# Stacked attention operands written from SBUF to SBUF instead of by way of DRAM, in a fused 32-sequence, two-layer kernel

## The chip, the cores and the metric

The kernel runs on one core of one Trainium2 chip, in one launch for all 32 sequences. The metric is the device time of that launch in microseconds (us).

## The reference, cut to what matters

The input is x of 32 sequences x 256 positions x 128 channels. Four blocks follow each other, each added to its input:

1. attention with 16 heads of 8 dimensions on a layer norm of x, with biases, and q and k rotated (rope);
2. a second, causal attention of the same shape without rope or biases, on another layer norm, then a mixture of 8 experts of which the top 2 count;
3. a state-space scan (Mamba, 256 inner channels, 16 states);
4. a mixture of 16 experts of which the top 4 count.

For the change only the two attentions matter. In each, for every head, the scores are the dot products of the 8 numbers of q with the 8 numbers of k:

```
att = einsum('bhqd,bhkd->bhqk', q, k) / sqrt(hd)
att = softmax(where(causal, att, -inf), axis=-1)
```

## The kernel before, in words

The 32 sequences are taken two at a time, as 16 pairs of 512 columns (T). A loop runs over the pairs as a software pipeline: `together(a, b)` does, on every engine, the attentions of pair `a` (called front) interleaved by hand with the experts and the scan of pair `b`, the pair before (called back). So there are 17 steps, of which 16 hold a front. Each engine has a fixed order of its own, written in its `together`, and engines meet on semaphores only.

Each front holds two attention stages, a = 0 and a = 1. A stage goes like this:

- TensorE makes q and k with the 128 output channels on the partitions: channel 8h + d of partition 8h + d is dimension d of head h. For a = 0 VectorE rotates them (`rope`).
- Each of q and k is split into three bf16 parts, whose sum is the float32 value: ScalarE writes the first (`first_parts`, L1346), VectorE the rest (L899, L901), ScalarE the second part (L1354), GpSimd the third (`third_parts`, L1593). They stand in `parts[:, w, i, :]` (w = 0 for q, 1 for k), each 128 partitions x 512 columns of bf16, 128 KB.
- For the scores every head needs its q and k with (part, dimension) on the partitions: 9 pairs of parts x 8 dimensions = 72 rows (KS), for all 16 heads along the free axis. These are `qs` and `ks`, each row 16 heads x 512 columns = 16 KB. Row block (i, j) holds q's part i in `qs` and k's part j in `ks`, so that one matmul of 72 rows sums all products of parts.
- SP issues the transfers that turn one layout into the other, in `front`. It writes each part to DRAM (`part_dram`, L416), some parts twice, 10 transfers of 128 KB. After all ten have landed (`copied`) it reads `qs` and `ks` back from there: 8 transfers of 16 rows (256 KB) and 2 of 8 rows (128 KB), L425.
- TensorE waits for all of them (`stacked`) and makes the scores a first time, only for their row maxima (`max_pass`, L511 the mask and L513 the scores). VectorE reduces them (`maximum`, L923). The maxima are turned (`max_turn`, L524) and split into two bf16 parts in `mparts`, which is a piece of `parts` (L1360, L932).
- SP writes these to DRAM (`max_dram`, L436), waits (`max_copied`), and reads them into rows 72 and 73 of `qs` (L439). There is one such pair of transfers for each stage and sequence. The second making of the scores (`scores`, L536 the mask, L538 and L544) uses 74 rows and so has the maximum subtracted. Exponent, values and projection follow.

TensorE is in order: in a = 0 its first `max_pass` stands ahead of the last two of the eight experts' down projections of the pair before (`down0`, L641), in a = 1 right behind the last step of the scan, ahead of `project_out` (L699). VectorE's `maximum` stands in the same places; in a = 1 the scan's last chunks (L1089, L1098) stand ahead of it and `finish_y` (L1120) behind the first two.

Of the kernel before, what the change touches and what calls it, by code (L numbers as in the profile page):

```python
# [28 lines left out]
BF16 = mybir.dt.bfloat16  # L29
# [3 lines left out]
C = 128  # L33
H = 16
HD = C // H
S = 256
NSEQ = 2
T = NSEQ * S
# [107 lines left out]
]  # L146

STEPS_DVE_A, STEPS_DVE_B, STEPS_ACT = 16, 40, 2
PARTS_AT = {0: ((0, 1), (2, 3), (4, 5)), 1: ((0, 3), (1,), (2,))}
PART_DMAS = sum(len(at) for parts_at in PARTS_AT.values() for at in parts_at)  # L150
STACK_AT = {0: (0, 1, 2, 4, 4), 1: (0, 2, 1, 0, 2)}
STACK_DMAS = sum(len(at) for at in STACK_AT.values())
W_READY = 15

# [25 lines left out]
def build_program(nc, inp, out, pairs):  # L182
# [4 lines left out]
    with ctx:  # L187
# [6 lines left out]
        def signal(name, per):  # L194
            return Signal(sem(name), per)
# [82 lines left out]
        gT = dtin[0:E1, :]  # L278


        part_dram = nc.dram_tensor("part_scratch", (2, 2 * NPART, HD, H, T), BF16, kind="Internal").ap()
        max_dram = nc.dram_tensor("max_scratch", (2, H, T), BF16, kind="Internal").ap()


        ps_sc = ctx.enter_context(nc.psum_tensor("ps_sc", [P, 2, 2 * T], F32))
        ps_am = ctx.enter_context(nc.psum_tensor("ps_am", [P, T], F32))
        ps_bc = ctx.enter_context(nc.psum_tensor("ps_bc", [P, 2 * T], F32))
# [2 lines left out]
        def ring(name, bufs, uses, quiet=(), kept=()):  # L290
# [33 lines left out]
        p1_ready = signal("p1_ready", 4)  # L324
        rest_ready = signal("rest_ready", 2)
        p2_ready, p3_ready = signal("p2_ready", 4), signal("p3_ready", 4)
        parts_out = signal("parts_out", 2 * PART_DMAS * 16)
        stacked = signal("stacked", 2 * STACK_DMAS * 16)
        m1_ready = signal("m1_ready", 4)
        max_out = signal("max_out", 4 * 16)  # L330
        max_in = [signal(f"max_in{s}", 2 * 16) for s in range(NSEQ)]
        xbias_ready = signal("xbias_ready", 1)
        acc0_ready = signal("acc0_ready", 1)
        xf_ready, xfl_ready, logits_ready = signal("xf_ready", 1), signal("xfl_ready", 1), signal("logits_ready", 1)
# [14 lines left out]
        dve_b = Steps(sem("dve_b"), STEPS_DVE_B)  # L349
        act_steps = Steps(sem("act_steps"), STEPS_ACT)  # L350

        raw_w1, raw_gu = da, (dbu, hst)
        W_RAW = [
            (raw_w1[:].rearrange("p a b -> p (a b)"), inp["w1"]),
            (raw_gu[0][:].rearrange("p a (e n) -> p (a e) n", n=2 * F1),
             inp["gate_up"][0:E1 // 2].rearrange("e h n -> h e n")),
# [4 lines left out]
        ]  # L361
        W_REST = [
            (ks[KS:KM, :, :], inp["ones"]),
            (wq[:, :], inp["wqT"]), (wqs[:, :], inp["wqsT"]), (wk[:, :], inp["wkT"]), (wks[:, :], inp["wksT"]),
            (wv[:, :], inp["wvT"]), (wo[:, :], inp["woT"]), (qk_bias[:, :], inp["qk_bias"]),
            (bv[:, :], inp["bv"]), (bo[:, :], inp["bo"]), (cos[:, :], inp["cos"]), (sin[:, :], inp["sin"]),
            (c_attn[:, :], inp["c_attn"]), (c_proj[:, :], inp["c_proj"]),
            (ln1[:, :], inp["ln1"]), (ln2[:, :], inp["ln2"]), (ln_g[:, :], inp["ln_g"]), (ln_b[:, :], inp["ln_b"]),
            (router0[:, :], inp["router0"]), (router1[:, :], inp["router1T"]),
            (w2[:, :, :], inp["w2"].rearrange("(k p) c -> p k c", p=P)),  # L370
# [19 lines left out]
        @block.sync  # L390
        def _(sp):
            for dst, src in W_RAW + W_REST:
                sp.dma_start(dst, src).then_inc(w_load, 16)

            def counted(*marks):

                for _, value in marks:
                    sp.lower_val(value)
                return marks

            def front(it, load_next):

                split = counted(*(part.at(it, 2 * a + w + 1) for a in range(2)
                                  for part in (p1_ready, p2_ready, p3_ready) for w in range(2)))
                copied = counted(*(parts_out.at(it, 16 * PART_DMAS * (a + 1)) for a in range(2)))

                maxima = counted(*(sc.released(it, ("mT", a, s)) for a in range(2) for s in range(NSEQ)))
                max_copied = counted(*(max_out.at(it, 16 * (n + 1)) for n in range(2 * NSEQ)))

                xin_read = counted(norm_a.at(it, 1), xbias_ready.at(it, 1))  # L410
                for a in range(2):
                    for i in range(NPART):
                        for w in range(2):
                            sp.wait_ge(*split[(a * NPART + i) * 2 + w])
                            for at in PARTS_AT[w][i]:
                                sp.dma_start(part_dram[w, at].rearrange("d h t -> h d t"), parts[:, w, i, :])\  # L416
                                  .then_inc(parts_out.sem, 16)
                    sp.wait_ge(*copied[a])
                    for n in range(len(STACK_AT[0])):

                        rows = slice(2 * n * HD, min(2 * (n + 1) * HD, KS))
                        blocks = (rows.stop - rows.start) // HD
                        for w, dst in enumerate((qs, ks)):
                            at = STACK_AT[w][n]
                            sp.dma_start(dst[rows, :, :].rearrange("r h t -> r (h t)"),  # L425
                                         part_dram[w, at:at + blocks].rearrange("b d h t -> (b d) (h t)"))\
                              .then_inc(stacked.sem, 16)
                    if a == 0 and load_next:
                        for mark in xin_read:
                            sp.wait_ge(*mark)  # L430
                        sp.dma_start(xin[:, :, :], x_dram[it + 1]).then_inc(x_loaded.sem, 16)
                    for s in range(NSEQ):

                        cols = slice(s * S, (s + 1) * S)
                        sp.wait_ge(*maxima[NSEQ * a + s])
                        sp.dma_start(max_dram[:, :, cols].rearrange("i h t -> h i t"), mparts[:, :, cols])\  # L436
                          .then_inc(max_out.sem, 16)
                        sp.wait_ge(*max_copied[NSEQ * a + s])
                        sp.dma_start(qs[KS:KM, :, cols], max_dram[:, :, cols]).then_inc(max_in[s].sem, 16)  # L439

            def back(it):

                finished, = counted(acc_added.at(it, E1))
                sp.wait_ge(*finished)
                sp.dma_start(out_dram[it], acc[:, :, :]).then_inc(out_stored.sem, 16)

            sp.dma_start(xin[:, :, :], x_dram[0]).then_inc(x_loaded.sem, 16)
            front(0, True)
            front(1, True)
            back(0)  # L450
            with sp.Fori(1, pairs - 2) as it:
                front(it + 1, True)
                back(it)
            front(pairs - 1, False)
            back(pairs - 2)
            back(pairs - 1)
            sp.wait_ge(*out_stored.at(pairs, 0))
# [3 lines left out]
        def _(pe):  # L461
# [65 lines left out]
            def scores(it, a, s, g):  # L527

                use = ("st", a, s, g)
                dst = sc.buf(use)  # L530
                pe.wait_ge(*sc.emptied(it, use))
                if g == 0:
                    pe.wait_ge(*max_in[s].at(it, 16 * (a + 1)))
                for j in range(2):
                    h, s0 = 2 * g + j, s * S
                    mm(dst[:, j * S:j * S + P], identb[:, :], mask_kq[:, :],  # L536
                       start=True, stop=False, skip_group_check=True)
                    mm(dst[:, j * S:(j + 1) * S], ks[0:KM, h, s0:s0 + P], qs[0:KM, h, s0:s0 + S],  # L538
                       start=False, stop=True, skip_group_check=True)
                for j in range(2):  # L540
                    h, s0 = 2 * g + j, s * S + P
                    cols = dst[:, 2 * S + j * P:2 * S + (j + 1) * P]
                    mm(cols, identb[:, :], mask_kq[:, :], start=True, stop=False)
                    last = mm(cols, ks[0:KM, h, s0:s0 + P], qs[0:KM, h, s0:s0 + P], start=False, stop=True)  # L544
                last.then_inc(sc.sem_full(use), 1)
# [294 lines left out]
        def _(dve):  # L840
# [350 lines left out]
            V.tensor_copy(mask_kq[:, :], tmp[:, P:2 * P]).then_inc(w_ready, 1)  # L1191
            V.tensor_copy(identb[:, :], ident[:, :]).then_inc(w_ready, 1)
            V.tensor_copy(pick[:, :], tmp[0:NPART * 2 * NS, 2 * P:2 * P + 2 * NS]).then_inc(w_ready, 1)
            V.memset(vaug[:, :, :], 1.0).then_inc(w_ready, 1)
            V.memset(upad[:, :, 0:NC - 1], 0.0).then_inc(w_ready, 1)
            V.memset(minus_half[:, :], -0.5).then_inc(w_ready, 1)
# [131 lines left out]
        def _(act):  # L1328
# [7 lines left out]

            def first_parts(it, a):

                act.wait_ge(*parts_out.at(it, 16 * PART_DMAS * a))
                for k, (which, src) in enumerate((("q", qf), ("k", kf))):  # L1340
                    if a == 0:
                        act.wait_ge(*qk_ready.at(it, k + 1))
                    else:
                        act.wait_ge(*sc.filled(it, (which, 1)))
                        src = sc.buf((which, 1))[:, 0:T]
                    A(parts[:, k, 0, :], src, ACT.Copy).then_inc(p1_ready.sem, 1)  # L1346
# [416 lines left out]
```

## Time and profile before

| | |
|---|---|
| time, median of 3 runs | 5480.86 us (5476.05 to 5482.09) |
| time of the profiled execution | 5473.56 us |
| span of the profiled execution | 5471.8 us |
| DVE (VectorE) busy | 3749.5 us (69%) |
| PE (TensorE) busy | 3395.4 us (62%) |
| ACT (ScalarE) busy | 1955.7 us (36%) |
| POOL (GpSimd) busy | 1838.2 us (34%) |
| DMA queue of SP | 135.06 MB, 16.4% of 16 engines' span |

A share is busy time over the whole span. The stages take turns in being limited by different engines, so the shares alone say little; the waits inside a stage say more. A release in brackets behind a row names what ended the idle time before the instruction.

### The profile page before, as it was taken

Reading aid. Unit: us, or ns where it says so; the run is one execution under the profiler, and the core shown is the slowest. Engines: PE = TensorE matmul, PEld = TensorE weight load, DVE = VectorE, ACT = ScalarE, POOL = GpSimd, SP = SyncE. Lnnn points to the kernel's source line nnn. Section 1 sums busy time; section 2 is a strip of 40 time slices with the busy share of each in tenths; the row PEclk is TensorE's granted clock in tenths of the full one; section 3 lists DMA queues with packets and bytes.
Section 4 is the critical chain, followed back from the end, with each engine's and each line's share of the span. In section 5 each row is a group of like instructions: output and inputs, shape, how many; then the busy total and the mean of one; then the engine's idle time right before and its main releaser. Section 6 shows DMA issues by size and latency. Waiting matters only on the chain.

```text
span 5471.8 us, 65683 instructions
## 1 busy us (share of the span) xinstructions
PE 3395.4 (62%) x21952; PEld 2389.8 (44%) x21952; DVE 3749.5 (69%) x6063; ACT 1955.7 (36%) x3475; POOL 1838.2 (34%) x900
## 2 busy tenths in 40 slices
PE   3566747576474765748576485775748667475744
PEld 2444526354362543526354262543526445263523
DVE  2367585876858667586775858667586675858757
ACT  1233334434234342334333244342343333344332
POOL 0033152432425233162431525324162331524334
PEclk8776768677686776869677686776868777687766
DMA  3211212012121021211012120121210112110100
GB/s 83 37 21 28 32 28 31 6 24 32 28 32 26 6 30 28 32 28 25 9 28 32 28 32 17 14 31 28 32 28 13 20 28 32 27 31 11 19 2 2
DMA packets 86662, 139.75 MB, mean 26 GB/s; under 512 B 14714, under 2 KB 80402, under 8 KB 81554
## 3 DMA queue, kind: packets, MB, share of 16 engines
q1 hardware_dynamic: 86292, 135.06, 16.4%
q8 instruction: 202, 3.31, 0.3%
q14 instruction: 168, 1.38, 0.1%
HBM read 87.83 MB, written 47.19 MB: 25 GB/s over the span
## 4 chain that ended last, share of the span: by engine, by line
PE 32%; issue 28%; DVE 16%; POOL 11%; DMA 8%; ACT 4%; SPq 2%; POOLq 0%; DVEq 0%; ACTq 0%
DMA sb_ks<-part_scratch 7%; PE ps_bb L736 5%; PE ps_sc L513 3%; POOL sb_dbu L1635 3%; POOL sb_y L1649 3%; PE ps_sc L511 3%; PE ps_am L563 3%; DVE sb_hst L1089 2%; PE ps_bc L712 2%; PE ps_bc L713 2%; PE ps_bc L714 2%; POOL sb_parts L1593 2%; DVE sb_xn L860 2%; POOL sb_y L1647 1%; SPq L425 1%
## 5 line engine op out<-in xcount | busy, mean ns | idle before, releaser
L1089 DVE TENSOR_TENSOR_SCAN sb_hst<-sb_da,sb_dbu 128x1024 f32<-128x1024 f32 x256 | 844.9, 3301 | 87.1 <-POOL sb_dbu L1635 87.1
L511 PE MATMUL ps_sc<-sb_mask_qk,sb_identb 128*128 128x128 bf16 x2048 | 484.0, 289 | 544.2 <-DMA sb_ks<-part_scratch 458.1
L1649 POOL TENSOR_TENSOR sb_y<-sb_y,sb_hst 128x1024 f32<-128x1024 f32 x224 | 653.6, 2921 | 403.8 <-DVE sb_hst L1098 403.8
L923 DVE TENSOR_REDUCE sb_mx<-ps_sc 128x4 f32<-128x1024 f32 (+1 forms) x384 | 462.2, 1220 | 444.9 <-PE ps_sc L513 438.7
L1603 POOL TENSOR_TENSOR sb_acc<-sb_acc,sb_y 128x512 f32<-128x512 f32 x256 | 334.4, 1306 | 1218.4 <-ACT sb_y L1495 1218.4
L1635 POOL TENSOR_TENSOR sb_dbu<-sb_brow,sb_u 128x1024 f32<-128x1024 f32 x128 | 429.3, 3354 | 559.1 <-DVE sb_u L1104 559.1
L511 PEld LDWEIGHTS ps_sc<-sb_mask_qk,sb_identb 128*128 128x128 bf16 x2048 | 275.0, 136 | 631.0 <-DMA sb_ks<-part_scratch 382.7
L1366 ACT ACTIVATE sb_tmp<-ps_sc 128x768 f32<-128x768 f32 x512 | 409.2, 808 | 363.9 <-PE ps_sc L544 360.2
L513 PE MATMUL ps_sc<-sb_ks,sb_qs 72*128 72x256 bf16 (+1 forms) x2048 | 504.0, 334 | 0.0
L1461 ACT ACTIVATE sb_da<-sb_dt,sb_decay 128x510 f32<-128x510 f32 x512 | 339.5, 713 | 317.1 <-DVE sb_hst L1089 316.3
L674 PE MATMUL ps_bc<-sb_bcp,sb_pick 96*128 96x512 bf16 x256 | 117.2, 555 | 511.4 <-DVE sb_hst L1098 509.5
L563 PE MATMUL ps_am<-sb_tmp,sb_vaug 128*32 128x256 f32 x2048 | 344.2, 414 | 61.0 <-ACT sb_tmp L1366 46.6
L736 PE MATMUL ps_bb<-sb_down,sb_hst 128*128 128x128 f32 x2048 | 306.4, 295 | 119.1 <-DVE sb_hst L1178 106.5
L736 PEld LDWEIGHTS ps_bb<-sb_down,sb_hst 128*128 128x128 f32 x2048 | 261.2, 200 | 168.0 <-ACT sb_y L1495 95.4
L1495 ACT ACTIVATE sb_y<-ps_bb,sb_half_gates 128x128 f32<-128x128 f32 x1024 | 291.2, 368 | 116.6 <-PE ps_bb L736 116.6
L1588 POOL TENSOR_TENSOR sb_rstd_b<-sb_ve_b,sb_minus_half 128x4 f32<-128x4 f32 x48 | 48.6, 1013 | 825.7 <-DVE sb_ve_b L854 825.7
L1098 DVE TENSOR_TENSOR sb_hst<-sb_hst,ps_bc 128x1024 f32<-128x1024 f32 x256 | 312.5, 1221 | 18.9
L1005 DVE SCALAR_TENSOR_TENSOR sb_x<-ps_bb,sb_ra_g,sb_x 128x128 f32<-128x128 f32 x512 | 144.0, 344 | 242.2 <-PE ps_bb L641 242.2
L674 PE MATMUL ps_bb<-sb_bcp,sb_pick 96*128 96x512 bf16 x256 | 137.3, 536 | 265.7 <-ACT sb_brow L1452 265.7
L513 PEld LDWEIGHTS ps_sc<-sb_ks,sb_qs 72*128 72x128 bf16 x2048 | 277.2, 135 | 47.9 <-issue 5.0
L536 PE MATMUL ps_sc<-sb_mask_kq,sb_identb 128*128 128x128 bf16 x1024 | 221.1, 237 | 121.8 <-DVE sb_xn L943 69.8
L1163 DVE TENSOR_SCALAR sb_dbu<-ps_bc,sb_gu_bias 128x512 f32<-128x512 f32 x256 | 192.0, 750 | 143.0 <-PE ps_bc L714 141.1
(206 smaller groups left out, 8095.1 us busy)
## 6 DMA issues: line engine op xcount, KB each, us to landing
part_scratch<-sb_parts SPq DMA_DIRECT2D x320, 128.0 KB, 2.4
sb_qs<-part_scratch SPq DMA_DIRECT2D x128, 256.0 KB
sb_ks<-part_scratch SPq DMA_DIRECT2D x128, 256.0 KB
sb_xin<-in_x SPq DMA_DIRECT2D x16, 256.0 KB, 21.5
sb_qs<-part_scratch SPq DMA_DIRECT2D x32, 128.0 KB
sb_ks<-part_scratch SPq DMA_DIRECT2D x32, 128.0 KB
out_y<-sb_acc SPq DMA_DIRECT2D x16, 256.0 KB, 2.4
sb_da<-in_w SPq DMA_DIRECT2D x1, 1024.0 KB
```

The lines of the kernel that those rows point to most:

```text
L511: mm(dst[:, (j + 1) * n - P:(j + 1) * n], identb[:, :], mask_qk[:, :], start=True, stop=False, skip_group_check=True)
L513: last = mm(dst[:, j * n:(j + 1) * n], qs[0:KS, h, q0:q0 + P], ks[0:KS, h, s * S:s * S + n], start=False, stop=True, skip_group_check=True)
L563: mm(am.buf(bank)[rows, col:col + S], vaug[:, 2 * s, cols_v], prob[:, j * S:(j + 1) * S], start=True, stop=False, skip_group_check=True)
L736: last = mm(bb.buf(use)[:, t * P:(t + 1) * P], act_bufs[e % 2][:, t * P:(t + 1) * P], down[:, e, :], start=True, stop=True)
L923: V.tensor_reduce(mx[:, 2 * s + qt, h0:h0 + 2 * T // n], sc.buf(use).rearrange("p (h k) -> p h k", k=n), AX.X, ALU.max, negate=True).then_ ...
L1089: V.tensor_tensor_scan(hsr.buf(use), dar.buf(use), dbr.buf(use), 0.0, ALU.mult, ALU.add)\
L1098: V.tensor_tensor(hsr.buf(use), hsr.buf(use), bc.buf(("C", g)), ALU.mult)\
L1366: A(pr.buf(use), sc.buf(use)[:, 0:768], ACT.Exp, scale=SCALE).then_inc(sc.sem_free(use), 1)
L1461: last = A(dar.buf(use)[:, j * T:(j + 1) * T].rearrange("p (s t) -> p s t", s=NSEQ)[:, :, 1:S], dt[:, d, :].rearrange("p (s t) -> p s t", ...
L1603: G(acc[:, :, :], acc[:, :, :], weighed[e % 2].rearrange("p (t c) -> p t c", c=C), ALU.add)\
L1635: G(dbr.buf(use).rearrange("p (j t) -> p j t", j=2), brow[:, :, :], u[:, d, :].unsqueeze(1).to_broadcast([P, 2, T]), ALU.mult).then_inc(db ...
L1649: ins = G(y[:, d, :, :], y[:, d, :, :], h2, ALU.add)
```

## The change

The scratch tensors in DRAM go. Each part is written straight from `parts` to the row blocks of `qs` or `ks` in which it is needed: 3 blocks for each of the 3 parts of q and of k, so 18 transfers of 128 KB for a stage, each to 8 partitions. They are issued part by part, as soon as that part is ready. For the block to be one plain copy, partition d x 16 + h of `parts` must hold dimension d of head h, so the columns of the weights of q and k stand dimension-major: VectorE reorders six 128 x 128 blocks once at the start, and the biases, cos and sin are loaded in that order. The row maxima also go directly, in two transfers of one row for each stage and sequence. `first_parts` waits for `stacked` where it waited for `parts_out`.

```diff
-PARTS_AT = {0: ((0, 1), (2, 3), (4, 5)), 1: ((0, 3), (1,), (2,))}
-PART_DMAS = sum(len(at) for parts_at in PARTS_AT.values() for at in parts_at)
-STACK_AT = {0: (0, 1, 2, 4, 4), 1: (0, 2, 1, 0, 2)}
-STACK_DMAS = sum(len(at) for at in STACK_AT.values())
-W_READY = 15
+STACK_DMAS = 2 * NPART * NPART
+W_READY = 21
...
-        part_dram = nc.dram_tensor("part_scratch", (2, 2 * NPART, HD, H, T), BF16, kind="Internal").ap()
-        max_dram = nc.dram_tensor("max_scratch", (2, H, T), BF16, kind="Internal").ap()
...
+        def by_dim(rows):
+            return rows.rearrange("(h d) n -> d h n", d=HD)
...
+        by_head = [tmp[:, (4 + n) * C:(5 + n) * C] for n in range(6)]
+        by_dims = [wq[:, :], wqs[:, :], wk[:, :], wks[:, :], c_attn[:, 0:C], c_attn[:, C:2 * C]]
...
                 for a in range(2):
                     for i in range(NPART):
-                        for w in range(2):
+                        for w, dst in enumerate((qs, ks)):
                             sp.wait_ge(*split[(a * NPART + i) * 2 + w])
-                            for at in PARTS_AT[w][i]:
-                                sp.dma_start(part_dram[w, at].rearrange("d h t -> h d t"), parts[:, w, i, :])\
-                                  .then_inc(parts_out.sem, 16)
-                    sp.wait_ge(*copied[a])
-                    for n in range(len(STACK_AT[0])):
-
-                        rows = slice(2 * n * HD, min(2 * (n + 1) * HD, KS))
-                        blocks = (rows.stop - rows.start) // HD
-                        for w, dst in enumerate((qs, ks)):
-                            at = STACK_AT[w][n]
-                            sp.dma_start(dst[rows, :, :].rearrange("r h t -> r (h t)"),
-                                         part_dram[w, at:at + blocks].rearrange("b d h t -> (b d) (h t)"))\
-                              .then_inc(stacked.sem, 16)
+                            for j in range(NPART):
+                                row = ((i, j) if w == 0 else (j, i))
+                                row = (row[0] * NPART + row[1]) * HD
+                                sp.dma_start(dst[row:row + HD, :, :], parts[:, w, i, :]).then_inc(stacked.sem, 16)
...
                         sp.wait_ge(*maxima[NSEQ * a + s])
-                        sp.dma_start(max_dram[:, :, cols].rearrange("i h t -> h i t"), mparts[:, :, cols])\
-                          .then_inc(max_out.sem, 16)
-                        sp.wait_ge(*max_copied[NSEQ * a + s])
-                        sp.dma_start(qs[KS:KM, :, cols], max_dram[:, :, cols]).then_inc(max_in[s].sem, 16)
+                        for i in range(2):
+                            sp.dma_start(qs[KS + i:KS + i + 1, :, cols], mparts[:, i, cols]).then_inc(max_in[s].sem, 16)
...
+            for dst, src in zip(by_dims, by_head):
+                V.tensor_copy(dst.rearrange("c (d h) -> c d h", d=HD), src.rearrange("c (h d) -> c d h", d=HD))\
+                    .then_inc(w_ready, 1)
...
-                act.wait_ge(*parts_out.at(it, 16 * PART_DMAS * a))
+                act.wait_ge(*stacked.at(it, 16 * STACK_DMAS * a))
```

## Rows read from the trace of the kernel before

**Rows 1.** The page: the chain that ended last, by engine, by line.

```profile
PE 32%; issue 28%; DVE 16%; POOL 11%; DMA 8%; ACT 4%; SPq 2%; POOLq 0%; DVEq 0%; ACTq 0%
DMA sb_ks<-part_scratch 7%; PE ps_bb L736 5%; PE ps_sc L513 3%; POOL sb_dbu L1635 3%; POOL sb_y L1649 3%; PE ps_sc L511 3%; PE ps_am L563 3%; DVE sb_hst L1089 2%; PE ps_bc L712 2%; PE ps_bc L713 2%; PE ps_bc L714 2%; POOL sb_parts L1593 2%; DVE sb_xn L860 2%; POOL sb_y L1647 1%; SPq L425 1%
```

**Rows 2.** The waits: engine and line, awaited; us in total, times, longest.

```profile
PE ps_sc L511 <- DMA sb_ks<-part_scratch: 458.1, 32, 34.5
DVE sb_mx L923 <- PE ps_sc L513: 438.7, 139, 32.5
...
SPq L439 <- DMA max_scratch<-sb_parts: 72.8, 64, 1.8
```

**Rows 3.** The timeline of one stage a = 0.

```profile
1917.09 7.34 SPq L416 DMA_DIRECT2D part_scratch<-sb_parts  x10
...
1927.12 0.34 SPq L425 DMA_DIRECT2D sb_qs<-part_scratch  x1
...
1940.05 1.13 DVE L1005 SCALAR_TENSOR_TENSOR sb_x<-ps_bb,sb_ra_g,sb_x 128x128 f32<-128x128 f32 x4 [2.14 <-PE ps_bb L641]
1952.43 0.29 PE L511 MATMUL ps_sc<-sb_mask_qk,sb_identb 128*128 128x128 bf16 x1 [12.42 <-DMA sb_ks<-part_scratch]
```

**Rows 4.** The timeline of one stage a = 1.

```profile
2083.28 7.08 SPq L416 DMA_DIRECT2D part_scratch<-sb_parts  x10
...
2085.56 4.26 POOL L1593 TENSOR_TENSOR sb_parts<-sb_tmp,sb_parts 128x512 bf16<-128x512 f32 x2 [0.19 <-ACT sb_parts L1354]
...
2092.12 0.32 SPq L425 DMA_DIRECT2D sb_qs<-part_scratch  x1
...
2114.55 1.22 DVE L1098 TENSOR_TENSOR sb_hst<-sb_hst,ps_bc 128x1024 f32<-128x1024 f32 x1
2118.20 0.10 PEld L511 LDWEIGHTS ps_sc<-sb_mask_qk,sb_identb 128*128 128x128 bf16 x1 [15.68 <-DMA sb_ks<-part_scratch]
...
2119.71 2.50 DVE L923 TENSOR_REDUCE sb_mx<-ps_sc 128x4 f32<-128x1024 f32 x2 [3.94 <-PE ps_sc L513]
```

**Rows 5.** Windows of that stage: length, engines' busy time, PEclk, DMA share, GB/s.

```profile
2096.00:2098.00 2.00, 0.00 (x0) 0.00 (x0) 1.88 (x2) 0.42 (x1) 0.00 (x0) 0.50 1.13 131
2098.00:2100.00 2.00, 0.00 (x0) 0.00 (x0) 2.00 (x2) 0.91 (x2) 1.03 (x1) 0.50 1.23 131
2100.00:2102.50 2.50, 0.10 (x1) 0.10 (x2) 2.46 (x3) 1.33 (x2) 2.50 (x1) 0.50 0.91 105
...
2109.50:2111.50 2.00, 0.00 (x0) 0.00 (x0) 1.88 (x2) 0.00 (x0) 0.00 (x0) 0.50 0.55 66
2111.50:2113.50 2.00, 0.00 (x0) 0.00 (x0) 2.00 (x2) 0.00 (x0) 1.11 (x1) 0.50 0.62 66
```

**Rows 6.** The same columns for the weights' load and the writes to DRAM.

```profile
4.00:6.00 2.00, 0.00 (x0) 0.00 (x0) 0.00 (x0) 0.00 (x0) 0.00 (x0) 1.00 0.96 353
2087.00:2088.00 1.00, 0.00 (x0) 0.00 (x0) 1.00 (x1) 0.57 (x1) 1.00 (x1) 1.00 0.80 220
```

**Rows 7.** SP's issues: of the page, KB each, us to landing; of a tile, duration in ns.

```profile
part_scratch<-sb_parts SPq DMA_DIRECT2D x320, 128.0 KB, 2.4
...
L416 SPq DMA_DIRECT2D part_scratch<-sb_parts x320: 517/598/616, 56.0 to 5059.5; - x160
```

**Rows 8.** The timeline of the first stage of all, with no pair before it.

```profile
56.02 7.22 SPq L416 DMA_DIRECT2D part_scratch<-sb_parts  x10
65.04 0.34 SPq L425 DMA_DIRECT2D sb_qs<-part_scratch  x1
...
90.67 0.10 PEld L511 LDWEIGHTS ps_sc<-sb_mask_qk,sb_identb 128*128 128x128 bf16 x1 [34.66 <-issue]
```

**Rows 9.** The timeline around the row maxima of one sequence.

```profile
1983.72 0.68 SPq L439 DMA_DIRECT2D sb_qs<-max_scratch  x1
...
1993.40 0.15 PEld L536 LDWEIGHTS ps_sc<-sb_mask_kq,sb_identb 128*128 128x128 bf16 x1
```

**Rows 10.** The timeline of the start.

```profile
13.42 0.43 SPq L393 DMA_DIRECT2D sb_c_attn<-in_c_attn  x1
...
34.63 0.22 DVE L1192 CAST sb_identb<-sb_ident 128x128 bf16<-128x128 f32 x1
```

**Rows 11.** The page: what went to and from DRAM.

```profile
HBM read 87.83 MB, written 47.19 MB: 25 GB/s over the span
```

More of the change, by code:

```diff
@@ L326, in build_program @@
         p2_ready, p3_ready = signal("p2_ready", 4), signal("p3_ready", 4)
-        parts_out = signal("parts_out", 2 * PART_DMAS * 16)
         stacked = signal("stacked", 2 * STACK_DMAS * 16)
         m1_ready = signal("m1_ready", 4)
-        max_out = signal("max_out", 4 * 16)
-        max_in = [signal(f"max_in{s}", 2 * 16) for s in range(NSEQ)]
+        max_in = [signal(f"max_in{s}", 4 * 16) for s in range(NSEQ)]
         xbias_ready = signal("xbias_ready", 1)
@@ L350, in build_program @@
         act_steps = Steps(sem("act_steps"), STEPS_ACT)
+        def by_dim(rows):
+            return rows.rearrange("(h d) n -> d h n", d=HD)
         raw_w1, raw_gu = da, (dbu, hst)
+        by_head = [tmp[:, (4 + n) * C:(5 + n) * C] for n in range(6)]
+        by_dims = [wq[:, :], wqs[:, :], wk[:, :], wks[:, :], c_attn[:, 0:C], c_attn[:, C:2 * C]]
         W_RAW = [
+            *((by_head[n], inp[name]) for n, name in enumerate(("wqT", "wqsT", "wkT", "wksT"))),
+            *((by_head[4 + n], inp["c_attn"][:, n * C:(n + 1) * C]) for n in range(2)),
             (raw_w1[:].rearrange("p a b -> p (a b)"), inp["w1"]),
@@ L363, in build_program @@
             (ks[KS:KM, :, :], inp["ones"]),
[L364 to L367, printed above, removed]
+            (wv[:, :], inp["wvT"]), (wo[:, :], inp["woT"]), (qk_bias[:, :], by_dim(inp["qk_bias"])),
+            (bv[:, :], inp["bv"]), (bo[:, :], inp["bo"]), (cos[:, :], by_dim(inp["cos"])), (sin[:, :], by_dim(inp["sin"])),
+            (c_attn[:, 2 * C:3 * C], inp["c_attn"][:, 2 * C:3 * C]), (c_proj[:, :], inp["c_proj"]),
             (ln1[:, :], inp["ln1"]), (ln2[:, :], inp["ln2"]), (ln_g[:, :], inp["ln_g"]), (ln_b[:, :], inp["ln_b"]),
@@ L404, in front @@
                                   for part in (p1_ready, p2_ready, p3_ready) for w in range(2)))
-                copied = counted(*(parts_out.at(it, 16 * PART_DMAS * (a + 1)) for a in range(2)))
                 maxima = counted(*(sc.released(it, ("mT", a, s)) for a in range(2) for s in range(NSEQ)))
-                max_copied = counted(*(max_out.at(it, 16 * (n + 1)) for n in range(2 * NSEQ)))
                 xin_read = counted(norm_a.at(it, 1), xbias_ready.at(it, 1))
@@ L532, in scores @@
                 if g == 0:
-                    pe.wait_ge(*max_in[s].at(it, 16 * (a + 1)))
+                    pe.wait_ge(*max_in[s].at(it, 32 * (a + 1)))
                 for j in range(2):
```

## The prediction

> **What bounds the kernel now.** I read the chain that ended last first: it moves between engines, and its largest single line is a transfer, the read of the stacked operands from DRAM, at 7% of the span [rows 1]. So I turned to the waits. TensorE waits for this read 32 times, once for each of the two attention stages of 16 pairs, 458 us in all, 14.3 us a time, and VectorE waits 439 us for the maxima's scores behind it [rows 2]. Then I read both kinds of stage in the timeline. The reader should measure one interval in it, from SP's first issue to TensorE's first mask matmul (L511).
>
> In a = 0 it is 1952.4 - 1917.1 = 35.3 us. TensorE arrives 12.4 us early, and VectorE has nothing left after 1941.2 [rows 3]. In a = 1 it is 2118.2 - 2083.3 = 34.9 us, but VectorE is still in the scan until 2115.8 and has idled only 3.9 us when the maxima reach it [rows 4]. The first stage, with no pair before it, takes 90.7 - 56.0 = 34.7 us [rows 8]. The transfers alone set this length; what runs beside them hardly matters. Of the 35 us about 9 are the writes to DRAM and 25 to 26 the read: 25.3, 26.1 and 25.6 us from its first issue to TensorE [rows 3, 4, 8].
>
> **What limits the read.** This decides the case. The windows show it going in sets, one row of 16 KB by each engine: 131 GB/s over 2.0 us is 262 KB, 16 rows; the next sets follow every 2.0 to 2.5 us [rows 5]. The last two sets have 8 rows only, and 66 GB/s over 2.0 us is 131 KB: half the bytes in the same time [rows 5]. So it is not total bandwidth that limits. Nor is it an engine that writes one row of one partition: the weights, also in rows of one partition, but spread over all 128, come at 353 GB/s, 22 GB/s for each of the 16 engines [rows 6], where a stacked row goes at 16 KB in 2.3 us, 7 GB/s. What the two kinds of set share is how densely they write: 16 engines into 16 neighbouring partitions, 8 into 8. I conclude that the destination limits, at a pace of one set for each narrow transfer, however many bytes less an 8-row one carries.
>
> The pace is 2.34 us: a 128 KB transfer that waits for nothing lands in 2.4 us, of which its issue pace of 0.6 us [rows 7] is data, so the ends cost about 2 us in all, and (25.4 - 2.0)/10 sets = 2.34.
>
> The Trainium skill, "SBUF — State Buffer", section "Door 1: The DMA port swizzle", says that DMA bandwidth depends on how many of 16 ports the partitions reach, four neighbouring partitions being one port; it measured 104 GB/s for 16 partitions and 27.6 for 4. The sets here, 262 KB in 2.34 us or 112 GB/s, agree. By its 27.2 GB/s a port an 8-partition transfer of 128 KB would take 2.41 us, the stage below 45.4 us in place of 44.1 and the whole some 40 us more: an estimate from that page.
>
> **The change part by part.**
>
> *Removed: the writes to DRAM and the wait between.* Ten issues and the wait `copied`, 1927.1 - 1917.1 = 10.0 us in a = 0 and 2092.1 - 2083.3 = 8.8 in a = 1 [rows 3, 4]. This is a real gain of some 9 us a stage.
>
> *Put in place of the read: 18 transfers of 8 partitions.* Before, 8 transfers of 16 rows and 2 of 8 made 10 sets. Now there are 18 sets: the same 2.36 MB, in transfers half as wide. No row shows a transfer from SBUF to SBUF. Its pace lies between 0.6 us, at which SP issued and the engines carried 1 KB pieces to DRAM (220 GB/s [rows 6], 0.6 us an issue [rows 7]), and 2.34 + 0.6 = 2.94 us, if fetching 1 KB pieces and writing them don't overlap. The row it is nearest to is the 8-row set: the same 128 KB into 8 neighbouring partitions. I take 2.34. The stage is then 18 x 2.34 + 2.0 = 44.1 us from the first issue.
>
> *The data are there in time.* The last part is ready 2085.56 + 4.26 = 2089.8, 6.5 us after the first issue [rows 4]; 18 issues take 18 x 0.6 = 10.8 us. At 2.34 us a transfer the queue has a backlog from its first microseconds, and neither the parts nor SP set the end.
>
> *Sum for a stage.* 44.1 - 35.3 = +8.8 (a = 0), 44.1 - 34.9 = +9.2 (a = 1), 44.1 - 34.7 = +9.4 (the first). Mean +9.1. Nothing hides it: TensorE, in order, already stands at the first maximum, with the last experts or the out projection queued behind, and VectorE with it. 32 x 9.1 = +291 us.
>
> *The row maxima, one hop instead of two.* SP's wait of 73 us goes [rows 2], about 1.1 us for each of 64. I cost this at nothing: the last hop is issued at 1983.7 and the scores that need it begin at 1993.4 [rows 9], while TensorE makes the other sequence's maxima. If that cover were gone it would be worth 1.1 us a time, 32 x 1.1 = 35 us at most for the first sequence of each stage.
>
> *The start.* Six more copies by VectorE at the 0.22 us of a 128 x 128 conversion, and two more loads at 0.43 us and a gap [rows 10]: 1.3 + 1.0, about +2 us, once.
>
> *The moved wait and the queues.* In a = 1 ScalarE's `first_parts` now waits for the stack of a = 0, done at 1917.1 + 44.1 = 1961 and wanted some 120 us later: nothing. The load of the next x stands behind 18 transfers instead of 20; it is wanted a whole pair later.
>
> The profiled execution took 5473.6 us. 5473.6 + 291 + 2 = 5767. It lies 7.3 us below the median of the runs shown, so I predict 5775.
>
> **The rivals.**
>
> *The narrow writes don't matter (faster).* The destination's limit belongs to reads of 16 KB rows from DRAM, and 1 KB pieces between partitions flow at the pace of issue. The stage takes 18 x 0.6 + 2.0 = 12.8 us. Then a = 0 gains TensorE's 12.4 us, and a = 1 the 3.9 us that VectorE idled, since its scan is next: 16 x 16.3 = 261 us, 5481 - 261 + 2 = 5222. The place is the 18 transfers at L425's successor; it decides in full below (1940.0 - 1917.1 - 2)/18 = 1.2 us a transfer, and the sign turns at (35 - 2)/18 = 1.83. For it speaks that 1 KB pieces ran at 220 GB/s [rows 6]; against it, that those went to DRAM from all partitions. The same page of the Trainium skill, in its summary of rules, gives 436 GB/s for SBUF to SBUF; that would be 0.3 us a transfer, which leaves the issue pace. I give it 0.11, and 0.09 to a pace between, such as 1.4 us: 27.2 us a stage, -8.1 and -3.9, 16 x 12.0 = -192, 5291.
>
> *Fetch and write add up (much slower).* At 2.94 us a stage takes 54.9 us, 32 x 20 = +640, 6120. Against it: the read now fetches and writes at once, or it could not hold 353 GB/s with the weights. 0.09.
>
> *No change.* A pace within 0.02 us of 1.83: 0.03.
>
> **How the numbers follow.** The forecast has 0.68: one row has the very shape (128 KB into 8 partitions), only its source differs. Its own range, for a pace of 2.2 to 2.6 us, is 41.6 to 48.8 us a stage, +6.8 to +14.0, 5700 to 5930. For 8 in 10 the range must take in the pace between of the faster side and a little of the slower rival: 5290 to 5950, which leaves out the full gain (0.11) and most of the sum of fetch and write (0.09). Faster by over 0.2% (11 us, about what a measurement of this kernel can tell): 0.20; within: 0.03; slower: 0.68 + 0.09 = 0.77.
>
> **What the profile after would show.** TensorE's wait at L511 grows from 458 to about 750 us, still 32 times, VectorE's at L923 about as much. From SP's first issue of a stage to L511 it is 44 us. In the windows the DMA moves about 56 GB/s, 8 rows every 2.3 us, from the first transfer of a stage to its last. What is written to HBM falls from 47 MB [rows 11] to about 5, and the time doesn't follow it. Wrong would be: windows of over 72 GB/s (128 KB in 1.83 us) in the stack, which make the change a gain; SP's 18 issues spread out by the parts' readiness instead of ahead of the data; or scores (L536) that had waited for the maxima after all.

## The result and the profile after

The changed kernel takes 5699.24 us (median of 4 runs, 5692.08 to 5699.5), the kernel before 5478.45 in the same comparison: a ratio of 1.0402, 95% interval 1.0384 to 1.0420. It is slower by 4%, 76 us less than the 5775 forecast. Its profiled execution took 5692.08 us over a span of 5690.3, 218.5 us longer than before.

The waits of the changed kernel, in us in total, times and longest (L495 is what L511 was, L907 what L923 was, for [rows 2]):

```profile
PE ps_sc L495 <- DMA sb_ks<-sb_parts: 700.8, 32, 43.3
DVE sb_mx L907 <- PE ps_sc L497: 661.4, 137, 41.1
```

The same 32 waits of TensorE are longer by 700.8 - 458.1 = 242.7 us, and VectorE's, behind them, by 661.4 - 438.7 = 222.7 us [rows 2]; the span grew by 218.5. One stage a = 1 in the timeline, which answers to [rows 4]:

```profile
2175.84 2.08 SPq L413 DMA_DIRECT2D sb_qs<-sb_parts  x3
2177.96 1.93 SPq L413 DMA_DIRECT2D sb_ks<-sb_parts  x3
2178.12 4.25 POOL L1580 TENSOR_TENSOR sb_parts<-sb_tmp,sb_parts 128x512 bf16<-128x512 f32 x2 [0.20 <-ACT sb_parts L1341]
2179.93 1.93 SPq L413 DMA_DIRECT2D sb_qs<-sb_parts  x3
...
2181.90 3.20 SPq L413 DMA_DIRECT2D sb_ks<-sb_parts  x3
...
2185.14 7.36 SPq L413 DMA_DIRECT2D sb_qs<-sb_parts  x3
...
2192.55 6.71 SPq L413 DMA_DIRECT2D sb_ks<-sb_parts  x3
...
2207.11 1.22 DVE L1082 TENSOR_TENSOR sb_hst<-sb_hst,ps_bc 128x1024 f32<-128x1024 f32 x1
2217.59 0.29 PE L495 MATMUL ps_sc<-sb_mask_qk,sb_identb 128*128 128x128 bf16 x1 [21.60 <-DMA sb_ks<-sb_parts]
...
2219.09 2.50 DVE L907 TENSOR_REDUCE sb_mx<-ps_sc 128x4 f32<-128x1024 f32 x2 [10.77 <-PE ps_sc L497]
```

From SP's first issue to TensorE it is now 2217.6 - 2175.8 = 41.8 us, where it was 34.9 [rows 4], and the scan, VectorE's own work, ends 9 us before. A stage a = 0 begins so and ends so, 42.3 us apart against 35.3 [rows 3]:

```profile
2005.56 2.04 SPq L413 DMA_DIRECT2D sb_qs<-sb_parts  x3
...
2047.89 0.29 PE L495 MATMUL ps_sc<-sb_mask_qk,sb_identb 128*128 128x128 bf16 x1 [19.41 <-DMA sb_ks<-sb_parts]
```

Read in the same way for all 32 stages, the interval is 42.2 us in the mean (37.7 to 43.3), where it was 34.6 (33.3 to 36.2): 241 us in all.

The windows of that stage a = 1, with the columns of [rows 5]: length, busy time of PE, PEld, DVE, ACT and POOL, clock, DMA share, GB/s.

```profile
2178.00:2180.00 2.00, 0.01 (x1) 0.00 (x0) 2.00 (x6) 1.76 (x4) 1.88 (x2) 1.00 0.59 69
2188.00:2190.00 2.00, 0.00 (x0) 0.00 (x0) 2.00 (x1) 0.00 (x0) 0.00 (x0) 0.50 0.57 58
2200.00:2210.00 10.00, 0.00 (x0) 0.00 (x0) 8.17 (x4) 0.00 (x0) 6.43 (x3) 0.50 0.57 62
...
2178.00:2216.00 38.00, 3.11 (x7) 0.51 (x6) 27.69 (x17) 7.08 (x12) 26.24 (x9) 0.53 0.57 60
```

No window shows a pause: 38 us at 60 GB/s, 131,072 bytes (one transfer) every 2.18 us. That is near the pace of the two 8-row sets of [rows 5], 131 KB in a window of 2.0 us each. And the page of the changed kernel says what the change did remove, against [rows 11]:

```profile
HBM read 11.28 MB, written 4.19 MB: 3 GB/s over the span
```

All of the scratch traffic, 43 MB written and 77 MB read, is gone, and the time went up.

### The profile page after: what moved, and what is told of

The parts are those of the page before. It is cut to its first block, busy times and chain, and to the rows that moved or that the text cites. A ratio compares the mean times of both kernels' runs of the same rounds, so it can differ in the third digit from the quotient of the medians.

```text
span 5690.3 us, 65614 instructions
## 1 busy us (share of the span) xinstructions
PE 3389.0 (60%) x21952; PEld 2392.2 (42%) x21952; DVE 3745.5 (66%) x6069; ACT 1955.9 (34%) x3475; POOL 1838.2 (32%) x900
## 4 chain that ended last, share of the span: by engine, by line
issue 37%; PE 28%; DVE 14%; POOL 14%; ACT 3%; SPq 2%; DMA 2%; POOLq 0%; DVEq 0%; ACTq 0%
POOL sb_y L1636 6%; PE ps_bb L720 5%; POOL sb_dbu L1622 4%; PE ps_sc L497 3%; PE ps_am L547 2%; DVE sb_hst L1073 2%; PE ps_bc L696 2%; PE ps_sc L495 2%; PE ps_bc L697 2%; PE ps_bc L698 2%; DMA sb_ks<-sb_parts 2%; DVE sb_xn L844 1%; POOL sb_y L1634 1%; SPq L413 1%; POOL sb_parts L1580 1%
## 5 line engine op out<-in xcount | busy, mean ns | idle before, releaser
L495 PE MATMUL ps_sc<-sb_mask_qk,sb_identb 128*128 128x128 bf16 x2048 | 472.7, 284 | 789.5 <-DMA sb_ks<-sb_parts 700.8
L907 DVE TENSOR_REDUCE sb_mx<-ps_sc 128x4 f32<-128x1024 f32 (+1 forms) x384 | 462.5, 1221 | 663.4 <-PE ps_sc L497 661.4
L495 PEld LDWEIGHTS ps_sc<-sb_mask_qk,sb_identb 128*128 128x128 bf16 x2048 | 270.2, 134 | 869.7 <-DMA sb_ks<-sb_parts 590.4
L1622 POOL TENSOR_TENSOR sb_dbu<-sb_brow,sb_u 128x1024 f32<-128x1024 f32 x128 | 445.3, 3479 | 540.9 <-DVE sb_u L1088 540.9
L497 PE MATMUL ps_sc<-sb_ks,sb_qs 72*128 72x256 bf16 (+1 forms) x2048 | 492.5, 328 | 0.0
```

The costliest lines, as they stand in the source:

```text
L495: mm(dst[:, (j + 1) * n - P:(j + 1) * n], identb[:, :], mask_qk[:, :], start=True, stop=False, skip_group_check=True)
L497: last = mm(dst[:, j * n:(j + 1) * n], qs[0:KS, h, q0:q0 + P], ks[0:KS, h, s * S:s * S + n], start=False, stop=True, skip_group_check=True)
L907: V.tensor_reduce(mx[:, 2 * s + qt, h0:h0 + 2 * T // n], sc.buf(use).rearrange("p (h k) -> p h k", k=n), AX.X, ALU.max, negate=True).then_ ...
L1622: G(dbr.buf(use).rearrange("p (j t) -> p j t", j=2), brow[:, :, :], u[:, d, :].unsqueeze(1).to_broadcast([P, 2, T]), ALU.mult).then_inc(db ...
```

## The experiments

The two accounts to tell apart were that the destination's partitions set the pace (Theory A), and that the engines or the 1 KB pieces from SBUF do (Theory B); SP's stretched issues are a third (C). The score matmuls sum over 72 rows in whatever order they stand, if `qs` and `ks` agree, so the rows can be dealt out over the partitions anew without any other edit.

### A block's rows 9 partitions apart

```diff
-                                row = (row[0] * NPART + row[1]) * HD
-                                sp.dma_start(dst[row:row + HD, :, :], parts[:, w, i, :]).then_inc(stacked.sem, 16)
+                                row = row[0] * NPART + row[1]
+                                sp.dma_start(dst[row:KS:NPART * NPART, :, :], parts[:, w, i, :]).then_inc(stacked.sem, 16)
```

> The changed kernel with one edit: block b's 8 rows stand at partitions b, b + 9, ..., b + 63 instead of 8b to 8b + 7. Same 18 transfers, same 8 pieces-of-16 shape, same source, same bytes, same issues; the score matmuls sum the same 72 rows. Theory A (the pace is set by how densely the destination's partitions lie): the transfers speed up from about 58 GB/s to over 100 GB/s, the stage falls from 42 us to 15 to 22 us, TensorE's wait at the first maximum nearly vanishes in a = 0, VectorE's in a = 1: time 5200 to 5260. Theory B (the pace is that of the engines that carry such a transfer, or of 1 KB pieces fetched from SBUF): windows stay at 58 GB/s, stage 42 us, time 5690 to 5700. Theory C (SP's issues or their back-pressure set the end): no change either, issues stay stretched to 2.2 us.

Measured: 5196.7 us, 0.9495 of the kernel before (0.9479 to 0.9511), just below the 5200 to 5260 of Theory A. One edit of an index takes 500 us off the changed kernel and makes it faster than both. A window of a stage a = 1, the timeline of its first and last issues and TensorE, and what is left of VectorE's wait:

```profile
1962.00:1964.00 2.00, 0.38 (x1) 0.00 (x0) 2.00 (x2) 0.00 (x0) 2.00 (x2) 0.50 0.55 176
```

```profile
1954.02 2.05 SPq L413 DMA_DIRECT2D sb_qs<-sb_parts  x3
...
1964.13 1.95 SPq L413 DMA_DIRECT2D sb_ks<-sb_parts  x3
1973.97 0.31 PE L495 MATMUL ps_sc<-sb_mask_qk,sb_identb 128*128 128x128 bf16 x1
```

```profile
DVE sb_mx L907 <- PE ps_sc L497: 169.8, 105, 14.8
```

The DMA share is about that of the changed kernel, 0.55 and 0.57, and the bytes in the same time are three times as many: the engines are as busy as before, and more gets through to the memory. The 18 issues take 12.1 us and are not stretched. TensorE starts 20 us after the first issue without a wait for a transfer, still behind the scan; it waits for one in the first two stages of all only. Shape, source and bytes of the transfers are as they were, so Theories B and C fall.

### The same, 2 partitions apart

```diff
-                                row = (row[0] * NPART + row[1]) * HD
-                                sp.dma_start(dst[row:row + HD, :, :], parts[:, w, i, :]).then_inc(stacked.sem, 16)
+                                row = row[0] * NPART + row[1]
+                                rows = (slice(row // 2 * 2 * HD + row % 2, (row // 2 + 1) * 2 * HD, 2) if row < 8
+                                        else slice(8 * HD, KS))
+                                sp.dma_start(dst[rows, :, :], parts[:, w, i, :]).then_inc(stacked.sem, 16)
```

> The same with a smaller spread: a block's 8 rows lie 2 partitions apart, over 16 neighbouring partitions (the ninth block stays dense). Theory A, a dose: twice the destination width gives about half the time for a transfer, 1.1 us, 115 GB/s in the windows, stage about 16 x 1.1 + 2 x 2.2 + 2 = 24 us, where TensorE in a = 0 still waits 1 to 2 us: time 5215 to 5290. Theories B and C: as the changed kernel, 5690 to 5700.

Measured: 5271.14 us, 0.9629 (0.9613 to 0.9645). Twice the width gave less than twice the pace: about 100 GB/s in the two windows below, not the 115 expected. TensorE still waits, 217 us in 32 times, and in most stages a = 0 it is 4 us where 1 to 2 were expected.

```profile
2008.00:2012.00 4.00, 1.62 (x4) 0.30 (x4) 4.00 (x2) 0.60 (x1) 4.00 (x2) 0.50 0.57 100
2012.00:2016.00 4.00, 0.36 (x1) 0.00 (x0) 3.88 (x2) 1.28 (x3) 1.13 (x1) 0.50 0.57 95
```

```profile
PE ps_sc L497 <- DMA sb_ks<-sb_parts: 216.7, 32, 27.6
```

### The kernel before, its reads spread out

```diff
-                        rows = slice(2 * n * HD, min(2 * (n + 1) * HD, KS))
-                        blocks = (rows.stop - rows.start) // HD
+                        rows = slice(n, 8 * HD, 4) if n < 4 else slice(8 * HD, KS)
+                        blocks = 2 if n < 4 else 1
```

> The kernel before, still by way of DRAM, with the 16 rows of each of the four wide reads 4 partitions apart (n, n + 4, ..., n + 60) instead of 16 neighbours; the 8-row reads stay. Theory A: a set of 16 rows takes 1.0 to 1.2 us in place of 2.3, so the read 8 x 1.2 + 2 x 2.3 + 2 = 16 us in place of 25.5 and the stage 26: time about 5480 - 16 x (9 + 4) = 5270. If the read was limited by DRAM or by its engines: 5480.

Measured: 5289.52 us, 0.9663 (0.9647 to 0.9679), 20 us above what was expected. So the read of the kernel before was under the same limit, as the prediction concluded from its sets alone. The sets of 16 rows now go at up to 262 GB/s where [rows 5] had 131; the last window is the end of the read, with the 8-row reads, which stayed dense.

```profile
2012.00:2014.00 2.00, 0.61 (x1) 0.10 (x1) 2.00 (x1) 1.15 (x2) 2.00 (x1) 0.50 1.03 262
2014.00:2016.00 2.00, 0.00 (x0) 0.00 (x0) 2.00 (x1) 0.04 (x1) 0.18 (x1) 0.50 1.12 229
2016.00:2018.00 2.00, 0.00 (x0) 0.00 (x0) 1.88 (x3) 1.33 (x2) 0.25 (x1) 0.50 0.93 188
...
2022.00:2024.00 2.00, 0.22 (x1) 0.00 (x0) 1.10 (x1) 0.00 (x0) 2.00 (x2) 0.50 0.78 90
```

With both spread, the direct way is worth 5289.5 - 5196.7 = 93 us over the way by DRAM. In the direct one the ninth block is spread too; with that block dense, as in the run 4 apart below, it is 5289.5 - 5203.1 = 86 us.

### The row maxima alone

The kernel before with this part of the diff only (cut; the semaphore counts change with it):

```diff
-                        sp.dma_start(max_dram[:, :, cols].rearrange("i h t -> h i t"), mparts[:, :, cols])\
-                          .then_inc(max_out.sem, 16)
-                        sp.wait_ge(*max_copied[NSEQ * a + s])
-                        sp.dma_start(qs[KS:KM, :, cols], max_dram[:, :, cols]).then_inc(max_in[s].sem, 16)
+                        for i in range(2):
+                            sp.dma_start(qs[KS + i:KS + i + 1, :, cols], mparts[:, i, cols]).then_inc(max_in[s].sem, 16)
```

> The kernel before with the row maxima's part of the change alone: two direct transfers of one row instead of a write to DRAM and a read. Forecast of the prediction: hidden, 5480 (within 0.2%). Rival: the scores do wait for the maxima, a gain of up to 35 us, 5445.

Measured: 5471.52 us, 0.9999 (0.9989 to 1.0008); the kernel before took 5472.92 in that comparison. Hidden, as forecast. The wait of SP for the maxima's write, the last line of [rows 2], is gone from its queue's waits, and the time did not follow.

### What spreading means: 8 and 4 partitions apart

In the lines of the edit before, `rows` is made otherwise, for 8 apart and for 4 apart:

```diff
+                                rows = slice(row, HD * HD, HD) if row < HD else slice(HD * HD, KS)
```

> The changed kernel with a block's 8 rows 8 partitions apart (b, b + 8, ..., b + 56, over 64 partitions; the ninth block stays dense). What does spreading mean? Theory D (distance: the farther apart, the better): 8 apart is about as good as 9 apart, 170 GB/s in the stack, time 5190 to 5215. Theory M (a map: partitions 32 apart share one way into the memory, 4 neighbours share another, so 8 apart reaches only four of them, as 2 apart does): about 100 GB/s and 5255 to 5285. The Trainium skill, SBUF — State Buffer, section Door 1: The DMA port swizzle, states such a map.

```diff
+                                rows = (slice(row // 4 * 4 * HD + row % 4, (row // 4 + 1) * 4 * HD, 4) if row < HD
+                                        else slice(HD * HD, KS))
```

> A block's 8 rows 4 partitions apart, within 32 neighbouring partitions (the ninth block stays dense). Theory D: between 2 apart (100 GB/s, 5271) and 9 apart (174 GB/s, 5197), behind 8 apart. Theory M: 4 apart reaches eight different ways in, as 9 apart does, so ahead of 8 apart though half as far spread: about 170 GB/s but for the ninth block, 5195 to 5215.

Measured: 8 apart 5273.1 us, 0.9637 (0.9616 to 0.9658), 4 apart 5203.12, 0.9506 (0.9490 to 0.9522). Windows of a stage, 8 apart and then 4 apart:

```profile
2000.00:2004.00 4.00, 1.42 (x3) 0.11 (x1) 4.00 (x2) 0.76 (x2) 4.00 (x2) 0.50 0.56 111
2004.00:2008.00 4.00, 0.00 (x0) 0.00 (x0) 3.88 (x3) 1.68 (x3) 0.57 (x1) 0.50 0.56 106
```

```profile
1964.00:1968.00 4.00, 1.22 (x3) 0.28 (x3) 3.97 (x3) 1.51 (x3) 4.00 (x2) 0.62 0.53 175
1968.00:1972.00 4.00, 0.85 (x2) 0.11 (x1) 4.00 (x2) 1.19 (x2) 4.00 (x2) 0.50 0.54 180
```

Distance alone is refuted: rows over 64 partitions are as slow as rows over 16, and rows over 32 as fast as rows over 72. A map with a period of 32 explains all five layouts. Count for 8 rows the groups of 4 neighbours that they touch, and let groups 32 apart be one (but for the ninth block and a few rows of the 9-apart layout all lie below partition 64). The GB/s are means over the 32 stages, with the lowest and the highest, each from 4 us after a stage's first issue until its transfers near their end (to 36, 14, 14, 12 and 12 us after it); the kernel before took 5473 to 5478 us in these comparisons:

| 8 rows of a transfer | groups reached | GB/s in the stack | time, us |
|---|---|---|---|
| neighbours (the changed kernel) | 2 | 61 (57 to 68) | 5699 |
| 2 apart, ninth block dense | 4 | 104 (103 to 106) | 5271 |
| 8 apart, ninth block dense | 4 | 105 (103 to 113) | 5273 |
| 4 apart, ninth block dense | 8 | 175 (167 to 181) | 5203 |
| 9 apart, all nine blocks | 7 or 8 | 168 (157 to 178) | 5197 |

The Trainium skill, "SBUF — State Buffer", section "Door 1: The DMA port swizzle", states this map: four neighbouring partitions are one port, and 32 more is the same port. The runs agree with this grouping. An estimate from its 27.2 GB/s a port is 54 for the first row, where 61 were measured, and 109 for the next two, where 104 and 105 were; its 218 for eight ports was not reached.

## Why the prediction was right, point by point

*What bounds the kernel.* The interval from SP's first issue to TensorE was the right thing to measure: it grew from 34.6 to 42.2 us in the mean, 241 us over the 32 stages, and the span by 218.5. That nothing hides it held inside the stages: VectorE idled longer in every one. But 23 us came back outside of them, which the sum did not have. TensorE's two lines of the maxima's scores were busy 965.2 us in place of 988.0, before and then after:

```profile
L511 PE MATMUL ps_sc<-sb_mask_qk,sb_identb 128*128 128x128 bf16 x2048 | 484.0, 289 | 544.2 <-DMA sb_ks<-part_scratch 458.1
L513 PE MATMUL ps_sc<-sb_ks,sb_qs 72*128 72x256 bf16 (+1 forms) x2048 | 504.0, 334 | 0.0
```

```profile
L495 PE MATMUL ps_sc<-sb_mask_qk,sb_identb 128*128 128x128 bf16 x2048 | 472.7, 284 | 789.5 <-DMA sb_ks<-sb_parts 700.8
L497 PE MATMUL ps_sc<-sb_ks,sb_qs 72*128 72x256 bf16 (+1 forms) x2048 | 492.5, 328 | 0.0
```

Whether that is what came back was not tried.

*What limits the read.* The step that decided the case was the comparison of 8-row with 16-row sets [rows 5]. The reading, a limit at the destination, is now shown from both sides: the changed kernel gets 500 us faster by dealing the rows out, and the kernel before gains 183 us by the same means while it still reads from DRAM. "How densely they write" was not quite it: rows 8 apart are not dense and go at 105 GB/s, so what counts is the groups reached.

*Eighteen transfers at 2.34 us.* The mechanism was right, the term was sized too high: the windows show 2.18 us, and a stage is 42.2 us in the mean, not 44.1. That is 62 us too much over 32 stages. The stages before were 34.6 us in the mean and not 35.0, since the stage a = 1 that the prediction read was one of the longer (34.9, 33.8 in the mean), which takes 12 us off that again. So the stages grew by 241 us where 291 were forecast: 50 of the 76 us that the forecast was off, and the 23 us above are most of the rest. The 25.4 us that the 2.34 is made from is none of the three reads; their mean, 25.7, gives 2.37 and some 17 us more, so this slip brought the forecast nearer by luck. 5699 lies at the lower edge of the forecast's own range, 5700 to 5930. Why 1 KB pieces from SBUF get a little more through than rows of 16 KB from DRAM was not tried.

*The data are there in time.* Right: the last part of that stage a = 1 is ready at 2178.12 + 4.25 = 2182.4, with 35 us of transfer ahead. The 18 issues did not keep the 0.6 us assumed: SP's stretched to 2.2 us, and took 2199.3 - 2175.8 = 23 us. This goes with the backlog, since with the rows 9 apart the issues kept their pace, and it did not set the end: SP was done 18 us before TensorE could start. The maxima come long after.

*The row maxima.* Nothing, as forecast; shown by their own run.

*The start.* Forecast +2 us, measured +4: the first transfer of parts is issued at 60.0 in place of 56.0 [rows 8]. The six copies took 1.2 us of it. The first conversion by VectorE, which waits for the loads, before and then after:

```profile
30.94 1.23 DVE L1189 CAST sb_w1h<-sb_da 128x2048 fp32r<-128x2048 f32 x1 [30.94 <-DMA sb_expert<-in_expert]
```

```profile
33.83 1.23 DVE L1173 CAST sb_w1h<-sb_da 128x2048 fp32r<-128x2048 f32 x1 [33.83 <-DMA sb_expert<-in_expert]
...
37.74 0.26 DVE L1179 COPY sb_wq<-sb_tmp 128x128 f32<-128x128 f32 x1
...
38.47 0.44 DVE L1179 COPY sb_c_attn<-sb_tmp 128x128 f32<-128x128 f32 x2
```

So the loads ended 2.9 us later, where 1 us was counted. Which of the reordered or added loads did that was not tried.

*The rivals.* "The narrow writes don't matter" was a fair picture of what transfers near the pace of issue would be worth, 5222; the layout 9 apart, at about 0.75 us a transfer (131 KB at 176 GB/s) where the rival had 0.6, reached 5197. Fetch and write did not add up to 2.94 us. A pace of 1.83 us, where the sign turns, is 72 GB/s; the changed kernel has 60, and every spread layout is above 100 and faster than the kernel before.

## What to carry to other kernels

Count what a transfer's destination reaches, not only its bytes and its trips: a copy that avoids DRAM but lands on 8 neighbouring partitions can be slower than a way through DRAM that lands on 16. Where the order of rows is free, as in the contraction of a matmul, deal them out with a step of 4 partitions, or of 9, and not of 2 or 8; it costs one index. In a trace, equal times for unequal bytes, as for sets of 8 and 16 rows here, hint at such a limit before any experiment. They would look the same if each engine had a limit of its own for a row, so a row like that of the weights, where the engines do more, belongs beside them.

## What the runs showed of the hardware that I had not expected

- The way into SBUF for transfers has a period of 32 partitions: 8 rows 8 apart went at 105 GB/s in the mean, 8 rows 4 apart at 175.
- A transfer to 8 partitions keeps a DMA share of 0.53 to 0.59 at 60, 100 and 176 GB/s alike, as if 8 of the 16 engines carry it. At 176 this is 22 GB/s for each of 8, what each of 16 had with the weights [rows 6], so the spread layout seems to end at its engines. The Trainium skill, "DMA: Bandwidth & Descriptors", section "Why a DMA increments its semaphore by 16 and not by 1", has the number of engines follow from the outermost sizes of both sides, 8 and 128 here, which gives 8; no run here changed that number alone.
- Backlog shows at SP: from about the twelfth of a stage's 18 transfers on, an issue took about 2.2 us in place of 0.65, as long as a transfer took. At 2.18 us a transfer some eight of 128 KB were then pending, an estimate from the stage a = 1 shown.
